# A recommendation tower: two tables looked up on TensorE, against every table gathered

### What is the reference?

```python
e = jnp.stack([tbl_0[ids[:, 0]], ..., tbl_31[ids[:, 31]]], axis=1)   # 2048 x 32 x 256
iu, ju = jnp.triu_indices(32, k=1)
z = jnp.einsum('bnd,bmd->bnm', e, e)[:, iu, ju]                      # 2048 x 496
h = jnp.concatenate([z, dense_ctx], axis=1)                          # 2048 x 512
h = jnp.maximum(h @ W_top1 + b_top1, 0.0)                            # 512 -> 512
h = jnp.maximum(h @ W_top2 + b_top2, 0.0)                            # 512 -> 256
y = h @ W_top3                                                       # 256 -> 1
```

### Which lines change?

No table is held in SBUF any more: the one-hot products, the split into bf16 parts and their loads are gone, and each tile has 32 gathers of four samples by 32 fields. A group of four gathers then is 16 whole samples, so that its move to `turned` is one copy. GpSimd's program is written out for all 16 tiles without a loop and waits, before each group of four gathers, for the turn of the same group two tiles before. The other engines write out two tiles and loop over two tiles for the rest; the last block of products of a tile comes behind the first turn of the next. The dense values are loaded once and copied by DVE; `b2` and `w3` are loaded as rows and turned by TensorE; weights are loaded at the start.

```diff
 def slot_order(table_rows):
-    by_size = sorted(range(len(table_rows)), key=lambda f: (table_rows[f], -f))
-    hot = sorted(by_size[:HOT])
-    return hot + [f for f in range(len(table_rows)) if f not in hot]
+    return list(range(len(table_rows)))
...
+ORDER = (("t", 0), ("p", 3), ("t", 1), ("t", 2), ("d", 0), ("t", 3), ("t", 4), ("d", 1), ("t", 5), ("t", 6), ("d", 2), ("t", 7))
+AFTER = {"feature": 3, "layer1": 5, "layer2": 6, "layer3": 7}
...
+        def use_of_turn(i, first, w):
+            place = ORDER.index(("t", w))
+            return (place - 1 if w else 0) if first else i * USES + (place - 1)
...
+        def tiles(eng, body):
+            body(0, True, False, 0)
+            body(1, False, True, 1)
+            with eng.Fori(1, TILES // 2) as pair:
+                for u in range(2):
+                    body(pair * 2 + u, False, False, u)
...
-                for u in range(2):
-                    pool.wait_ge(ids_landed[0], 32)
-                    pool.wait_ge(rows_now_set, known[u])
-                    if not first:
-                        pool.wait_ge(ring_ready, turned_count[u])
-                    for kind, w in schedule(first and u == 0, last and u == 1):
-                        if kind == "turn":
-                            for k in gathers(w, hots(first, last, u)):
-                                pool.indirect_dma_start(
-                                    rows[u][:, k, :], None, table,
-                                    bass.IndirectOffsetOnAxis(ap=rows_now[:, u, k:k + 1], axis=0),
-                                ).then_inc(rows_landed[u][w], 16)
+            for t in range(TILES):
+                if t < 2:
+                    pool.wait_ge(rows_known, t + 1)
+                for w in range(NG):
+                    if t > 1:
+                        pool.wait_ge(ring_ready, 2 * (use_of_turn(t - 2, t == 2, w) + 1))
+                    for k in range(w * FG, (w + 1) * FG):
+                        pool.indirect_dma_start(
+                            rows[t % 2][:, k, :], None, table,
+                            bass.IndirectOffsetOnAxis(ap=rows_all[:, t, k:k + 1], axis=0),
+                        ).then_inc(rows_landed[t % 2][w], 16)
...
-            def look_up(u, hot, bank, c):
-                for h in range(hot):
-                    for v in range(VC):
-                        for part in range(PARTS):
-                            pe.matmul(bank[:, h, :], hot_part[:, part, h, v, c * P:(c + 1) * P],
-                                      one_hot[:, u, v, h, :], start=(v == 0 and part == 0),
-                                      stop=(v == VC - 1 and part == PARTS - 1))
...
+            def turn(i, use, slot, w, first, u):
+                if not (first and use < RING):
+                    moved_up_to(use + 1 - RING)
+                pe.wait_ge(rows_landed[u][w], (i - u + 2) * (8 * FG))
                 for c in range(DC):
-                    for k in gathers(w, hot):
-                        turned_row = pe.transpose(bank[c][:, (k + hot) % FG, :], rows[u][:, k, c * P:(c + 1) * P], ident[:])
-                    turned_row.then_inc(ring_ready, 1)
+                    for f in range(FG):
+                        last = pe.transpose(ring_ps[slot][:, c, f, :], rows[u][:, w * FG + f, c * P:(c + 1) * P], ident[:])
+                    last.then_inc(ring_ready, 1)
...
+        def move_turned(eng, copy, c, use, slot, w):
+            eng.wait_ge(ring_ready, use * 2 + (1 + c))
+            copy(turned[:, c, w * FG * Q:(w + 1) * FG * Q, :].rearrange("p s f -> p (s f)"),
+                 ring_ps[slot][:, c, :, :].rearrange("p f s -> p (f s)")).then_inc(ring_moved[c], 1)
...
-            def make_one_hot(n, slot):
-                dve.wait_ge(ids_turned, n)
-                for v in range(VC):
-                    last = dve.tensor_scalar(one_hot[:, slot, v, :, :], ids_ps[:], row_no[:, v:v + 1], None, ALU.is_equal)
-                last.then_inc(one_hot_made, 1)
```

More of the change, by code:

```diff
@@ L73, in pick_order @@
             order.append(row(j, j + k) if j + k < n else row(j + k - n, j + 1))
[L74 to L98, removed]
+    order += [n * (n - 1) // 2 + d for d in range(n_dense)]
+    rows = np.array(order).reshape(-1, P).T
+    columns = np.arange(HIDDEN).reshape(P, -1).T.reshape(-1)
+    return rows[:, :, None], columns[None, None, :]
+ORDER = (("t", 0), ("p", 3), ("t", 1), ("t", 2), ("d", 0), ("t", 3), ("t", 4), ("d", 1), ("t", 5), ("t", 6), ("d", 2), ("t", 7))
+AFTER = {"feature": 3, "layer1": 5, "layer2": 6, "layer3": 7}
 def lay_out_ids(ids, fields):
     n_samples, n = ids.shape
[L105 to L112, removed]
+    tiles = ids[sample_order(n_samples).reshape(P, -1).T][:, :, fields]
+    out = tiles.reshape(-1, P // SQ, SQ, n).transpose(1, 3, 0, 2).reshape(P, -1, SQ)
+    return np.ascontiguousarray(out, dtype=np.int32)
 def first_rows(n_tiles, table_rows, fields):
-    n = len(fields)
     begin = np.concatenate([[0], np.cumsum(table_rows)])
[L120 to L124, removed]
+    return np.tile(begin[fields], P // len(fields)).astype(np.float32).reshape(P, 1)
 def dlrm_tower(nc, dense, ids, starts, table, table_rows, fields, w1, b1, w2, b2, w3, out):
-    TILES, N = starts.shape[1:]
+    TILES, G = ids.shape[1:]
     B = TILES * P
@@ L144, in dlrm_tower @@
     USES = NG + BLOCKS
[L145 to L150, removed]
+    assert G == N and H1 == HIDDEN and DC == 2 and ND == HALF and USES == len(ORDER) and USES % RING == 0
     with ExitStack() as ctx:
@@ L160, in sem @@
             return ctx.enter_context(nc.semaphore(name))
[L162 to L166, removed]
+        ids_all = sb("ids_all", [P, TILES, G], I32)
+        starts_sb = sb("starts_sb", [P, 1])
+        rows_all = sb("rows_all", [P, TILES, G], I32)
+        rows = [sb(f"rows{u}", [P, G, D]) for u in range(2)]
         turned = sb("turned", [P, DC, P, N])
@@ L231, in dlrm_tower, with uses_of, pick @@
         y_stored = sem("y_stored")
-        def pick(copy, u, half):
+        def uses_of(i, first):
+            if first:
+                for n, (kind, k) in enumerate(x for x in ORDER if x[0] != "p"):
+                    yield n, n % RING, kind, k
+            else:
+                for n, (kind, k) in enumerate(ORDER):
+                    yield i * USES + (n - 1), (n - 1) % RING, kind, k
+        def use_of_turn(i, first, w):
+            place = ORDER.index(("t", w))
+            return (place - 1 if w else 0) if first else i * USES + (place - 1)
+        def pick(copy, half):
             j, end = ((0, HALF - 1), (HALF - 1, N - 1))[half]
@@ L254, in samples_done @@
[L254 to L271, removed]
@@ L272, in dlrm_tower @@
-        IDS_USE = 8
-        first_row = [sum(table_rows[:f]) for f in fields[:HOT]]
+            return copy(picked[:, j * HALF:end * HALF].rearrange("p (j k) -> p j k", k=HALF), pairs)
+        def tiles(eng, body):
[4 more added lines that the diff above has]
+                    body(pair * 2 + u, False, False, u)
+        block = ctx.enter_context(nc.Block())
         @block.sync
@@ L276, in _ @@
         def _(sp):
[L278 to L284, removed]
@@ L293, in body @@
-            def body(i, first, last):
-                for u in range(2):
-                    if not first:
-                        sp.wait_ge(feat_ready, i * 2 + (u - 1))
-                    sp.dma_start(picked[:, u, F1 - ND:], dense[bass.ds(i * (2 * P) + u * P, P), :]).then_inc(dense_landed[u], 16)
-            steps(sp, body)
+            sp.dma_start(ids_all[:, 0:1, :], ids[:, 0:1, :]).then_inc(ids_landed[0], 16)
+            sp.dma_start(starts_sb[:], starts).then_inc(starts_landed, 16)
@@ L340, in _ @@
         @block.tensor
         def _(pe):
-            def ring_free(i, u, first, use):
-                if not (first and u == 0 and use < RING):
-                    for moved in ring_moved:
-                        pe.wait_ge(moved, i * (2 * USES) + (u * USES + use + 1 - RING))
-            def look_up(u, hot, bank, c):
-                for h in range(hot):
-                    for v in range(VC):
-                        for part in range(PARTS):
-                            pe.matmul(bank[:, h, :], hot_part[:, part, h, v, c * P:(c + 1) * P],
-                                      one_hot[:, u, v, h, :], start=(v == 0 and part == 0),
-                                      stop=(v == VC - 1 and part == PARTS - 1))
@@ L357, in turn @@
-            def turn(i, u, first, last, use, w):
-                ring_free(i, u, first, use)
-                bank = [ring_ps[use % RING][:, c, :, :] for c in range(DC)]
-                hot = hots(first, last, u)
-                if w == 0 and hot:
-                    if first:
-                        pe.wait_ge(parts_made_act, 2 * HOT)
-                        pe.wait_ge(parts_made_dve, 2 * HOT)
-                    pe.wait_ge(one_hot_made, i * 2 + u)
-                    for c in range(DC):
-                        look_up(u, hot, bank[c], c)
```

(162 more changed lines are left out.)

276 lines of the change are left out of this document (51 added, 225 removed).

### Where does the old version spend its time?

One profiled execution on the slowest core, in us unless ns is written; L12 is line 12 of the kernel. 1 busy time (PEld: TensorE's weight loads), 2 busy tenths in 40 slices (PEclk: granted clock), 3 DMA queues, 4 the chain that ended last, 5 costly groups with the idle time before them and its releaser, 6 DMA issues.

```text
span 1143.8 us, 12921 instructions
## 1 busy us (share of the span) xinstructions
PE 639.5 (56%) x5008; PEld 573.2 (50%) x5008; DVE 252.0 (22%) x681; ACT 184.3 (16%) x598; POOL 467.4 (41%) x497
## 2 busy tenths in 40 slices
PE   2207366293662936539274482835729266393698
PEld 2106166193551926429273382824729156291597
DVE  2006023041130402204031140311404013040232
ACT  1004021030110202002020120201203021020232
POOL 6770714607245071541706327073360723617100
PEclk9658568597685967759576595866958569595698
DMA  5530301303122030220302203031130311303100
GB/s 150 177 103 8 105 28 55 88 1 101 38 63 80 5 106 28 73 69 15 104 18 83 60 28 104 6 95 47 37 101 0 105 37 49 89 14 104 31 1 1
DMA packets 28811, 68.86 MB, mean 60 GB/s; under 512 B 11579, under 2 KB 12347, under 8 KB 28539
## 3 DMA queue, kind: packets, MB, share of 16 engines
q0 software_dynamic: 23520, 64.26, 19.7%
q1 hardware_dynamic: 5270, 4.31, 1.2%
HBM read 68.52 MB, written 0.01 MB: 60 GB/s over the span
## 4 chain that ended last, share of the span: by engine, by line
PE 46%; issue 25%; another core or an unknown queue 22%; DVE 3%; ACT 2%; POOL 1%; DMA 1%; SPq 0%; ACTq 0%; DVEq 0%
PE ring_ps L399 20%; PE ring_ps L380 9%; PE feat_ps L433 9%; PE ring_ps L353 3%; PE hid_ps L447 2%; DVE squares L630 1%; POOL rows L333 1%; PE hid_ps L455 1%; PE feat_ps L423 1%; PE ring_ps L476 1%; ACT blocks L550 0%; ACT feats L650 0%; ACT turned L537 0%; DVE hot_part L586 0%
## 5 line engine op out<-in xcount | busy, mean ns | idle before, releaser
L333 POOL DMA_INDIRECT rows<-in_table,rows_now x490 | 466.7, 952 | 596.3 <-PE ring_ps L399 448.7
L399 PE MATMUL ring_ps<-turned 128*128 128x128 f32 x2048 | 252.4, 283 | 45.0 <-DVE blocks L550 41.1
L380 PE MATMUL ring_ps<-ident,rows 128*128 128x128 f32 x980 | 167.1, 305 | 192.1 <-issue 171.2
L399 PEld LDWEIGHTS ring_ps<-turned 128*128 128x128 f32 x2048 | 244.2, 199 | 53.0 <-DVE blocks L550 42.8
L380 PEld LDWEIGHTS ring_ps<-ident,rows 128*128 128x128 f32 x980 | 128.4, 156 | 223.1 <-issue 214.0
L433 PE MATMUL feat_ps<-feats,w_sb 128*128 128x128 f32 x480 | 100.9, 363 | 172.0 <-issue 120.3
L433 PEld LDWEIGHTS feat_ps<-feats,w_sb 128*128 128x128 f32 x480 | 91.5, 275 | 178.8 <-issue 125.3
L353 PE MATMUL ring_ps<-one_hot,hot_part 125*128 125x128 bf16 x1056 | 78.2, 227 | 50.6 <-issue 50.1
L550 DVE COPY blocks<-ring_ps 32x256 f32<-32x256 f32 x128 | 53.0, 414 | 223.8 <-PE ring_ps L399 162.4
L353 PEld LDWEIGHTS ring_ps<-one_hot,hot_part 125*128 125x128 bf16 x1056 | 64.8, 101 | 61.2 <-issue 61.1
L541 DVE COPY turned<-ring_ps 128x18 f32<-128x18 f32 (+10 forms) x196 | 31.3, 167 | 263.9 <-remote 135.6
(11 more groups left out here) (37 smaller groups left out, 150.1 us busy)
## 6 DMA issues: line engine op xcount, KB each, us to landing
rows<-in_table,rows_now POOLq DMA_INDIRECT x490
hot_rest<-in_table SPq DMA_DIRECT2D x2, 1000.0 KB
w_sb<-in_W_top SPq DMA_DIRECT2D x1, 1024.0 KB
w_sb<-in_W_top SPq DMA_DIRECT2D x1, 512.0 KB
picked<-in_dense_ctx SPq DMA_DIRECT2D x16, 8.0 KB
ids_all<-in_ids SPq DMA_DIRECT2D x1, 238.0 KB, 2.7
starts_sb<-in_starts SPq DMA_DIRECT2D x1, 224.0 KB, 2.8
ids_all<-in_ids SPq DMA_DIRECT2D x1, 34.0 KB, 1.8
```

What stands on the lines that cost most here:

```text
L333: pool.indirect_dma_start(rows[u][:, k, :], None, table, bass.IndirectOffsetOnAxis(ap=rows_now[:, u, k:k + 1], axis=0),).then_inc(rows_lan ...
L380: turned_row = pe.transpose(bank[c][:, (k + hot) % FG, :], rows[u][:, k, c * P:(c + 1) * P], ident[:])
L399: last = pe.matmul(product, x, x, start=(c == 0), stop=(c == DC - 1))
```

### How fast was the old version?

| what | value |
|---|---|
| time, median of 3 (lowest, highest) | 646.59 us (646.3, 646.83) |
| span of the profiled execution | 1143.8 us |
| mean granted clock of TensorE in it | 0.728 |
| busy: PE / DVE / ACT / POOL | 639.5 / 252.0 / 184.3 / 467.4 us |
| gathers | 490, 466.7 us busy |
| indirect DMA | 64.26 MB in 23520 packets |
| chain that ended last | PE 46%, issue 25%, another core or an unknown queue 22% |

### What did the forecast say?

GpSimd's rate of issuing gathers was taken as the bound: 646.6 us plus 22 more gathers at 1.254 us, 27.6 us, gave 674.2 us. Predicted 674 us, range 668 to 682 us, slower with chance 0.92.

### Faster or slower?

Run time went up by 3.6%.

The kernel after takes 669.0 us (four runs, 668.82 to 671.11), the kernel before 646.44 us beside it (median of four): a ratio of 1.0355, 95% interval 1.0339 to 1.0371. It is 22.6 us slower; 27.6 us were forecast.

A forecast was written before the change was run, and what follows sets the result against it.

The forecast's parts named there:

- The kernel is bound by the rate at which GpSimd issues gathers: GpSimd's gathers, timed run: back to back, 0.949 us each plus 0.305 us idle, one every 1.254 us.
- the sum of gathers: Kernel before: first gather at 4.38 us, 490 gathers 614.5 us, long gather 1.9 us, work behind 21.2 us: 641.9 us.
- the last rows' landing: End of the kernel before: some microseconds for the last rows to land bring 641.9 us to the timed 646.59 us.
- The rival, that the idle 0.305 us between gathers was the profiler's and TensorE set the time: Unprofiled gathers 0.95 us apart, TensorE setting 646 us; dropping lookups would bring about 620 us; chance of faster 0.06.
- The finer waits of GpSimd gain little: GpSimd's wait per four slots: frees buffers earlier, gains at most the few microseconds not accounted for.
- All that the lookups needed ran beside the gathers, and dropping it buys nothing at the end: Lookups of two resident tables: products, one-hot tiles, splitting and 2 MB of loads run beside the gathers; dropping them gains nothing.
- one long gather: GpSimd in the kernel before: one gather of 2.805 us may go, -1.9 us; satisfied waits and loop exit may cost as much.
- The work behind the last gather stays the same: End of the kernel: one turn, a quarter of the products and the layers after the last gather remain unchanged.

### Why was the prediction right, and where its sum was not?

The main cause of the slower time is the number of gathers, 512 in place of 490. GpSimd issues them one behind the other from 3.8 us to 642.6 us, one every 1.250 us, and the 22 more cost 27.5 us. The kernel is 22.6 us slower and not 27.5 us because a side effect of dropping the lookups gave back 6.1 us, and a longer end took 2.4 us of that again.

- *The kernel is bound by the rate at which GpSimd issues gathers.* Right, and shown from both sides. The kernel after with 22 gathers left out takes 640.9 us, 28.1 us less. The kernel before with all fields gathered takes 675.25 us, 28.4 us more. The first trace, of 1143.8 us with 448.7 us in which GpSimd waited for TensorE, spoke against this reading, and the sum of gathers was the better witness: a second trace of the same kernel has a span of 644.0 us and a single wait of 0.3 us. Why the first traced execution went so differently was not found. The sum itself came out 4.7 us short of the timed 646.6 us, and the prediction put this down to the last rows' landing; in the second trace the last turn starts 2.9 us after the last gather's start, 1.25 us of which the sum had counted, and three long gathers that the sum did not have make 4.2 us, among smaller differences either way.
- *The rival, that the idle 0.305 us between gathers was the profiler's and TensorE set the time.* It fell: the execution that was traced of the kernel after took 669.03 us itself, like the others, with 0.30 us between its gathers, and in it TensorE waits 113.1 us for rows, while GpSimd never waits longer for TensorE than the 0.3 us that it leaves between gathers anyway.
- *The finer waits of GpSimd gain little.* Right: with one wait a tile the kernel takes 669.4 us.
- *All that the lookups needed ran beside the gathers, and dropping it buys nothing at the end, but for one long gather, whose 1.9 us the new waits and the loop's exit may eat up.* This is the term that was mis-sized. Dropping the split of the two tables gave back 6.1 us: four gathers of 2.26 to 2.74 us, not one, each begun during a VectorE subtract of 2.29 us and ended 0.82 us behind it. The trace that the prediction was made from shows only one, because GpSimd was waiting for TensorE while the other three subtracts ran; so its slower execution misled the sum here, though it did not in the count of gathers. Subtracts of the same size put into the kernel after cost 7.0 us; cut into eight pieces each in the kernel before they cost 5.4 us less. Loading the tables at another time changed nothing (646.1 us), and memsets of VectorE of 1.76 to 6.88 us, which read nothing, left the gathers beside them at 0.90 to 0.95 us.
- *The work behind the last gather stays the same.* Off by 2.4 us: from the start of the last gather to the end it takes 22.2 us before and 24.6 us after. The last turn comes 3.4 us after the start of the last gather where it was 2.9 us, as TensorE is still at the third block of products. The last products begin 1.8 us after that turn where it was 0.9 us: they now wait until the last turn's values have been moved, where the first of them needed only values moved earlier. From there to the last tile's first layer it is 8.4 us where it was 7.8 us, and from that layer to the end 11.0 us where it was 10.6 us. The 32 products of that layer took 5.96 us after and 5.47 us before: the granted clock is at its lower level, 1.2 GHz, from about 653.9 to 660.7 us after, having fallen while TensorE had no products for 3.45 us, and from about 633.6 to 637.0 us before, having fallen behind four short transposes and 2.45 us without products. That these differences make up the 2.4 us is read from the traces; only one of the waits was tried. ScalarE, which copies the dot products that the layers need, waits for two transposes of VectorE where it waited for one; put back to one, the kernel was no faster (669.7 us).

The traces' sum: gathers 27.5 - 6.1, start 0.5 us earlier (3.81 against 4.32 us), end 2.4 us longer, which is 23.3 us. The spans differ by 667.2 - 644.0 = 23.2 us. That the time fell into the stated range of 668 to 682 us, 1.0 us above its lower end, owes something to luck: the two misses, -6.1 and +2.4 us, partly cancel, and without the longer end the time would have been some 666.6 us.

### What carries over to other kernels?

Where one engine issues at a steady rate from start to end, the time is a count times a period (beside a start and an end), and a lookup on an engine with idle time that saves one issue is worth one period: 2.85 us of products on TensorE saved 1.25 us each time. This must end when TensorE is full; no run came that far, and the one with the fewest gathers, 482, took 633.5 us with TensorE 87% busy. Check such a sum against the time before trusting a wait in a trace whose span is far from it. And look at the slowest instructions of the bounding engine, not only at their mean: what runs beside them on another engine may hold them up.

### What did the runs show of the hardware?

In the three sizes tried a gather's time hardly depends on what it gathers: 0.946 us for 128 rows of 1 KB, 0.944 us for 128 rows of 512 bytes, 0.903 us for 64 rows, and 0.30 us to the next in all three. The Trainium skill, "DMA: Bandwidth & Descriptors", in the anatomy of a DMA on the gpsimd path, says that many descriptors can be emitted before their added cost shows; the 0.7 ns a row worked out from these sizes agrees. The 0.86 us that a gather takes beside its rows is an estimate from the same figures (0.903 us less 64 x 0.7 ns).

A VectorE subtract with two inputs in SBUF stops a gather that begins inside it until the subtract ends: one of 125 x 2048 elements took 2.28 us, and the gather begun 0.8 us into it ended 0.82 us behind it. Two gathers that began 0.03 and 0.04 us into such a subtract, in the kernel before with all fields gathered, took their plain 0.95 us; the next one was held. A memset of the same size, which has no input, holds no gather (0.95 us), and one of 6.88 us does not either (0.90 us). A long instruction with a single input in SBUF was not tried; 32 transposes of 1.0 us in the kernel after left all gathers but the first under 1 us. The Trainium skill, "SBUF — State Buffer", section on the two sides of SBUF, says that VectorE and GpSimd share a pair of ports as an exclusive lock, held for a whole instruction by whichever starts first, and that a VectorE operation with two SBUF inputs takes it, but only against a GpSimd instruction that reads SBUF. The gather's row numbers lie in SBUF, and the traces agree with such a lock; pieces of 125 x 256 let gathers through at 0.99 to 1.18 us each. That this pair is what the gather waits for is not shown by a run of its own; the runs show the subtract as the cause, and that its length in one instruction is the cost.
